# Where weights and x2 tiles wait: spilling eight x2 tiles to DRAM, and one transposed pair, in an eight-core mixer kernel

### What does this kernel compute?

```python
def attn(x):                       # causal running mean over t
    wei = softmax(where(tril == 0, -inf, tril))
    return einsum('ts,bsc->btc', wei, x)

def ffn(x, ...):                   # 64 slots, D = 1024, H = 512, top 8
    slot_mean = S.mean(axis=1)     # S = slot_init
    h = gelu(concat([x, slot_mean]) @ w1 + b1)
    logits = (h @ w2 + b2) / (abs(tau) + 0.1)
    alpha = one_hot(top_k(logits, 8)) * softmax(top_k values)   # [t, 64]
    si = einsum('bts,btd->bsd', alpha, x) / (alpha.sum(1) + 1e-8)
    gi = si @ Wih.T + bih;  gh = S @ Whh.T + bhh
    r, z = sigmoid(i_r + h_r), sigmoid(i_z + h_z)
    n = tanh(i_n + r * h_n)
    S_new = (1 - z) * n + z * S
    q, k, v = S_new @ wq + bq, S_new @ wk + bk, S_new @ wv + bv
    y = layernorm(S_new + softmax(q @ k.T / 16) @ v) * ln_g + ln_b
    return einsum('bts,bsd->btd', alpha, y @ wvp + bvp) @ wo + bo

x = x + layernorm(attn(layernorm(x)))      # gives x2
x = x + layernorm(ffn(layernorm(x)))
```

### Which lines change?

The two tensors in DRAM change: wbf goes, and x2_d comes. The first eight x2 tiles (four pairs) are stored to x2_d in iterations 4 to 7. Groups 3 to 6 of the weights are loaded into the places in sb_x that these pairs leave; groups 0 to 2 go to wsl, 7 to x1b, 8 to 10 to msl, and 11 and 12 to the first two places of wsl after groups 0 and 1. All 13 are loaded by GpSimd's queue, cast on the way. Groups 0 to 6 are loaded within the pipeline. Before the output part, the eight tiles are read back, each pair when its weights have been used and group 12 has landed, and their output tiles come last. xT holds one pair where it held two. ORDER is new, with hidden_a ahead of hidden_b of the same pair. The slot mean, bias rows and tau are put at iteration 0, and const_sum at iteration 2; the gate products are put at the head of iterations 5, 7 and 9.

```diff
-NC = 1
+NSP = 4
-NSL = NW + NC + NMID
 ORDER = [
-    ("sq_c", 0), ("trans", -3), ("make_x1", 1), ("scale2", 0), ("gelu_b", -3), ("weigh", -4),
-    ("gelu_a", -3), ("slot_in", -10), ("cumsum", 1), ("stats", 6), ("evac_t", -3), ("sq_x", -1),
-    ("make_x2", 0), ("logits", -3), ("top", -3), ("make_x3", -2), ("shift", -3), ("sq_c", 1),
-    ("slot_in", -9), ("hidden_b", -2), ("make_x3", -1), ("sq_x", 0), ("scale2", 1), ("stats", 7),
-    ("exps", -3), ("make_x1", 4), ("trans", -2), ("cumsum", 2), ("evac_t", -2), ("hidden_a", -2),
-    ("make_x2", 1),
+    ("make_x2", -1), ("trans", -3), ("logits", -3), ("sq_c", 0), ("slot_in", -10), ("slot_in", -9),
+    ("make_x3", -2), ("evac_t", -3), ("top", -3), ("stats", 6), ("cumsum", 1), ("sq_x", -1),
+    ("scale2", 0), ("hidden_a", -2), ("shift", -3), ("exps", -3), ("sq_c", 1), ("hidden_b", -2),
+    ("make_x3", -1), ("stats", 7), ("gelu_a", -2), ("scale2", 1), ("trans", -2), ("make_x1", 3),
+    ("gelu_b", -2), ("make_x1", 4), ("make_x2", 0), ("cumsum", 2), ("weigh", -3), ("sq_x", 0),
+    ("evac_t", -2),
 ]
...
-    wbf_d = nc.dram_tensor("wbf", [NG, GC, P, D], BF16, kind="Internal").ap()
+    x2_d = nc.dram_tensor("x2", [2 * NSP * P, D], F32, kind="Internal").ap()
...
-        xT = sba("xT", [P, 2 * 8 * 2 * P], BF16)
+        xT = sba("xT", [P, 8 * 2 * P], BF16)
...
-                            kT[j], khA.get(j // 2 - 2), khB.get(j // 2 - 2))
+                            kT[j], khA.get(j // 2 - 1), khB.get(j // 2 - 1))
...
+        def slot_mean():
+            t = DV.put(lambda v: v.tensor_reduce(smf[:], sT[:].rearrange("p (c s) -> p c s", s=NS),
+                                                 axis=AX, op=OP.add), kst)
+            return DV.put(lambda v: v.tensor_scalar(smT[:], smf[:], 1.0 / NS, None, op0=OP.mult), t)
...
-        CAST_AT = {7: (4,), 8: (5,), 11: (6,), 12: (7,), 13: (8,), 14: (10,), 15: (11,)}
+        SPILL_AT = {4: 0, 5: 1, 6: 2, 7: 3}
+        LOAD_AT = {6: (2,), 7: (3,), 8: (4,), 9: (5,), 10: (0, 1), 12: (6,)}
...
+        def pair(p):
+            return sb_x[:, 2 * p * D:2 * (p + 1) * D]
+
         def slot(g):
-            w = g % NSL
-            ten, k = (wsl, w) if w < NW else (x1b, 0) if w == NW else (msl, w - NW - NC)
+            if NW <= g < NW + NSP:
+                return pair(g - NW).bitcast(BF16)
+            ten, k = ((wsl, g) if g < NW else (x1b, 0) if g == 7 else (msl, g - 8) if g < 11 else (wsl, g - 11))
...
-            if i == 1:
+            if i in GATE_AT:
...
+            if i == 0:
+                ksm = slot_mean()
                 kbr = bias_rows()
                 kit = tau_row()
+            if i == 2:
+                kc0 = const_sum()
+                kcr = const_row()
...
+            if i in SPILL_AT:
+                p = SPILL_AT[i]
+                kspill[p] = SP.dma(sem("x2"), lambda e, p=p: e.dma_start(
+                    out=x2_r[:, 2 * p:2 * p + 2, :], in_=pair(p).rearrange("p (j c) -> p j c", c=D)),
+                    kx2[2 * p], kx2[2 * p + 1])
+            for g in LOAD_AT.get(i, ()):
+                p = g - NW
+                free = ((kspill[p], kv[2 * p + 1], kx3[2 * p + 1]) if p >= 0 else
+                        (tt["slots"],) if g < 2 else ())
+                tw[g] = group("wm", slot(g), wmid_d[g], *free)
...
-                tw[NW] = group("wm", slot(NW), wmid_d[NW], kC[NT - 1])
+                tw[7] = group("wm", slot(7), wmid_d[7], kC[NT - 1])
...
-        for g in range(NW + NC, NSL):
-            fetch(g)
-        stream = iter(range(NSL, NG))
+        for g, free in ((8, (last_h,)), (9, (last_h, last_l, last_sqx)), (10, after_ab)):
+            tw[g] = group("w", slot(g), wmid_d[g], *free)
...
         kr = proj(G_R, siT, 0, ksiT, None, kLe[NP - 1])
-        feed(2)
+        for g in (11, 12):
+            tw[g] = group("w", slot(g), wmid_d[g], kuse[GC * (g - 11) + GC - 1])
...
+        for p in range(NSP):
+            k = SP.dma(sem("back"), lambda e, p=p: e.dma_start(
+                out=pair(p).rearrange("p (j c) -> p j c", c=D), in_=x2_r[:, 2 * p:2 * p + 2, :]),
+                kspill[p], kuse[GC * (NW + p) + GC - 1], tw[12])
+            kback[2 * p] = kback[2 * p + 1] = k
...
-        for j in range(NT + 1):
+        turns = list(range(2 * NSP, NT)) + list(range(2 * NSP))
+        for u, j in enumerate(turns):
...
-                    xs(j), R[:], s2[:, j:j + 1], xs(j), op0=OP.mult, op1=OP.add), ks2[j])
+                xs(j), R[:], s2[:, j:j + 1], xs(j), op0=OP.mult, op1=OP.add), ks2[j], kback.get(j))
```

More of the change, by code:

```diff
@@ L132, in _build @@
     out_r = out_d.rearrange("(j p) c -> p j c", p=P)
+    x2_r = x2_d.rearrange("(j p) c -> p j c", p=P)
     def row(ap, n, parts):
@@ L220, in x3s @@
             return x3b[:, (j % NX3) * D:(j % NX3 + 1) * D]
-        xTv = xT[:].rearrange("p (u c t k) -> p u c t k", u=2, t=2, k=P)
+        xTv = xT[:].rearrange("p (c t k) -> p c t k", t=2, k=P)
         xin = {}
@@ L275, in _build @@
         load_whh(0)
-        t = DV.put(lambda v: v.tensor_reduce(smf[:], sT[:].rearrange("p (c s) -> p c s", s=NS),
-                                             axis=AX, op=OP.add), kst)
-        ksm = DV.put(lambda v: v.tensor_scalar(smT[:], smf[:], 1.0 / NS, None, op0=OP.mult), t)
         kst1, kr1, kx1, kC, kq, ks2, kx2, kv, kr3, kx3 = ({} for _ in range(10))
@@ L365, in evac_t @@
         def evac_t(j):
-            kxT[j] = DV.put(lambda v: v.tensor_copy(xTv[:, j // 2 % 2, :, j % 2, :],
+            kxT[j] = DV.put(lambda v: v.tensor_copy(xTv[:, :, j % 2, :],
                                                     XB.rearrange("p (c k) -> p c k", k=P)),
-                            kT[j], khA.get(j // 2 - 2), khB.get(j // 2 - 2))
+                            kT[j], khA.get(j // 2 - 1), khB.get(j // 2 - 1))
         def hidden(i, bank, jcs, out, *need):
@@ L375, in hidden @@
                         ob, w1a[:, dc * H + jc * P:dc * H + (jc + 1) * P],
-                        xT[:, (8 * (i % 2) + dc) * 2 * P:(8 * (i % 2) + dc + 1) * 2 * P], start=(q == 0 and dc == 0), stop=False,
+                        xT[:, dc * 2 * P:(dc + 1) * 2 * P], start=(q == 0 and dc == 0), stop=False,
                         skip_group_check=True), kxT[2 * i], kxT[2 * i + 1], kw1a, *need)
@@ L527, in _build @@
         WHH_AT = {0: 1, 2: 2}
-        CAST_AT = {7: (4,), 8: (5,), 11: (6,), 12: (7,), 13: (8,), 14: (10,), 15: (11,)}
-        kcast = {}
+        SPILL_AT = {4: 0, 5: 1, 6: 2, 7: 3}
+        LOAD_AT = {6: (2,), 7: (3,), 8: (4,), 9: (5,), 10: (0, 1), 12: (6,)}
+        kspill = {}
         GATE_AT = {5: 0, 7: 1, 9: 2}
+        def pair(p):
+            return sb_x[:, 2 * p * D:2 * (p + 1) * D]
         def slot(g):
-            w = g % NSL
-            ten, k = (wsl, w) if w < NW else (x1b, 0) if w == NW else (msl, w - NW - NC)
+            if NW <= g < NW + NSP:
+                return pair(g - NW).bitcast(BF16)
+            ten, k = ((wsl, g) if g < NW else (x1b, 0) if g == 7 else (msl, g - 8) if g < 11 else (wsl, g - 11))
             return ten[:, k * GC * D:(k + 1) * GC * D]
@@ L553, in _build @@
         for i in range(-4, NP + 6):
-            if i == 1:
+            if i in GATE_AT:
+                g = GATE_AT[i]
+                t = gate_h(g, BB, kgB[i - 3])
+                tt["ghB"] = kgh[g]
+                if g < 2:
+                    load_x(24 + 4 * g, 2, t)
+                    load_x(26 + 4 * g, 2, t)
+                else:
+                    tt["slots"] = t
+            if i == 0:
+                ksm = slot_mean()
                 kbr = bias_rows()
                 kit = tau_row()
+            if i == 2:
+                kc0 = const_sum()
+                kcr = const_row()
             if i in WHH_AT:
                 load_whh(WHH_AT[i])
[L559 to L566, removed]
+            if i in SPILL_AT:
[8 more added lines that the diff above has]
+                tw[g] = group("wm", slot(g), wmid_d[g], *free)
             if i == NP:
-                tw[NW] = group("wm", slot(NW), wmid_d[NW], kC[NT - 1])
+                tw[7] = group("wm", slot(7), wmid_d[7], kC[NT - 1])
             if i == NP + 2:
@@ L572, in _build @@
                 busy(16, SPARE, kx2[NT - 2])
-            if i == NP + 4:
                 kdn = weight_sum(range(NT - 4, NT))
             for name, off in ORDER:
-                if name == "hidden_b" and i + off == 0:
-                    kc0 = const_sum()
-                    kcr = const_row()
                 if name == "stats" and 2 * i + 4 < NPAIRED:
@@ L591, in _build @@
                     STAGE[name](n)
[L593 to L601, removed]
         ea.close()
@@ L616, in _build @@
         svT = x1b[:, 4 * D:5 * D]
-        svf = wsl[:, 4 * D:6 * D].bitcast(F32)
+        svf = wsl[:, 8 * D:10 * D].bitcast(F32)
         qd = sbm("qd", [P, 2 * P], BF16)
@@ L626, in _build @@
         last_c = kC[NT - 1]
-        last_h = khA[NP - 1]
+        last_h = khB[NP - 1]
         last_l = kL[NP - 1]
@@ L769, in _build @@
         kqk = kuse[27]
```

(31 more changed lines are left out.)

### Where does the old version spend its time?

One profiled execution on the slowest core, in us unless ns is written; L12 is line 12 of the kernel. 1 busy time (PEld: TensorE's weight loads), 2 busy tenths in 40 slices (PEclk: granted clock), 3 DMA queues, 4 the chain that ended last, 5 costly groups with the idle time before them and its releaser, 6 DMA issues.

```text
span 321.3 us, 5703 instructions; the slowest of 8 cores (304.6 to 321.3 us)
## 1 busy us (share of the span) xinstructions
PE 222.9 (69%) x1784; PEld 130.0 (40%) x1806; DVE 204.0 (63%) x358; ACT 178.3 (55%) x332; POOL 165.4 (51%) x236
## 2 busy tenths in 40 slices
PE   0024566985897997968959988995608975888600
PEld 0001224763674774755747778742303321111000
DVE  0447949799889787798893766344302316999930
ACT  0025461886495896894886987323101027999800
POOL 3464894795676886997777773000000004566500
PEclk9999697999798999997988999999965995555555
DMA  6999999999999999899999999799996002999996
GB/s 157 305 225 180 211 233 243 226 260 233 256 251 201 194 206 171 108 154 148 101 116 110 114 106 114 181 246 250 187 213 220 1 0 119 361 336 345 342 349 242
DMA packets 25312, 64.38 MB, mean 200 GB/s; under 512 B 1942, under 2 KB 2454, under 8 KB 25282
## 3 DMA queue, kind: packets, MB, share of 16 engines
q0 software_dynamic: 11376, 22.22, 50.8%
q1 hardware_dynamic: 13104, 41.23, 40.1%
q10 hardware_dynamic: 802, 0.57, 0.7%
HBM read 69.45 MB, written 24.12 MB: 291 GB/s over the span
## 4 chain that ended last, share of the span: by engine, by line
PE 29%; DVE 22%; ACT 15%; DMA 11%; issue 11%; POOL 6%; DVEq 1%; ACTq 0%; POOLq 0%; SPq 0%
ACT x1b L871 9%; PE R L374 8%; DMA wsl<-wbf 8%; DMA sT<-slotT 3%; DVE bn L288 3%; DVE bn L289 3%; PE R L540 3%; POOL x1b L305 3%; DVE sb_x L339 2%; DVE sb_x L879 2%; PE R L458 2%; DVE db L447 2%; PE R L319 2%; PE R L358 2%; PE R L682 2%
## 5 line engine op out<-in xcount | busy, mean ns | idle before, releaser
L374 PE MATMUL R<-xT,w1a_s 128*128 128x256 bf16 x512 | 66.4, 277 | 0.0
L328 ACT ACTIVATE junk<-R 128x1024 bf16<-128x1024 f32 x32 | 32.6, 1020 | 38.1 <-PE R L324 37.9
L374 PEld LDWEIGHTS R<-xT,w1a_s 128*128 128x128 bf16 x512 | 49.8, 100 | 9.4 <-issue 0.4
L351 POOL TENSOR_SCALAR x3b_s<-sb_x,nm,vr 128x1024 bf16<-128x1024 f32 x32 | 39.2, 1224 | 19.3 <-PE R L458 6.9
L339 DVE SCALAR_TENSOR_TENSOR sb_x<-R,sqs,sb_x 128x1024 f32<-128x1024 f32 x32 | 40.9, 1277 | 10.9 <-POOL sqs L336 10.9
L879 DVE SCALAR_TENSOR_TENSOR sb_x<-R,sqs,sb_x 128x1024 f32<-128x1024 f32 x32 | 38.9, 1284 | 3.3 <-POOL sqs L877 3.3
L305 POOL TENSOR_SCALAR x1b<-sb_x,nm,r 128x1024 bf16<-128x1024 f32 x32 | 39.2, 1228 | 2.8 <-POOL r L299 2.0
L863 PE MATMUL R<-svd,aT 64*128 64x512 bf16 x64 | 29.8, 594 | 11.3 <-DVE sb_x L879 8.7
L343 ACT ACTIVATE junk<-sb_x,nm 128x1024 bf16<-128x1024 f32 x32 | 36.4, 1138 | 0.0
L871 ACT ACTIVATE x1b<-R 128x1024 bf16<-128x1024 f32 x32 | 32.8, 1024 | 5.3 <-PE R L863 2.0
L322 PE MATMUL R<-x1b,cmat 128*128 128x512 bf16 x32 | 14.0, 438 | 27.9 <-POOL x1b L305 27.9
(11 more groups left out here) (152 smaller groups left out, 356.2 us busy)
## 6 DMA issues: line engine op xcount, KB each, us to landing
out<-sb_x SPq DMA_DIRECT2D x32, 512.0 KB, 9.3
sb_x<-x SPq DMA_DIRECT2D x15, 1024.0 KB, 23.5
wbf<-wmid POOLq DMA_DIRECT2D x7, 1024.0 KB, 25.5
sb_x<-whh POOLq DMA_DIRECT2D x4, 1024.0 KB, 55.0
wsl<-wmid POOLq DMA_DIRECT2D x4, 1024.0 KB, 22.7
msl<-wbf SPq DMA_DIRECT2D x4, 1024.0 KB, 9.4
wsl<-whh POOLq DMA_DIRECT2D x2, 1024.0 KB, 66.3
wsl<-wbf SPq DMA_DIRECT2D x2, 1024.0 KB, 20.8
```

The source lines that it names most:

```text
L328: kq[j] = AC.put(lambda a: a.activation(junk[:], RR[j % 2][:], AF.Square, scale=1.0 / 32.0, accum_out=sq[:, j:j + 1]), kC[j], tt.get("junk"))
L351: kx3[j] = PO.put(lambda g: g.tensor_scalar(x3s(j), xs(j), nm[:, j:j + 1], r3[:, j:j + 1], op0=OP.add, op1=OP.mult), t, kx2[j], ksi.get(j ...
L374: PE.quiet(lambda e, jc=jc, dc=dc, ob=ob, q=q: e.matmul(ob, w1a[:, dc * H + jc * P:dc * H + (jc + 1) * P], xT[:, (8 * (i % 2) + dc) * 2 * ...
```

### How fast was the old version?

| what | value |
|---|---|
| median of 3 runs | 323.95 us (321.87 to 324.37) |
| profiled execution, slowest core | 322.88 us, span 321.3 us (core 4) |
| spans of the 8 cores | 304.6 to 321.3 us, mean granted clock 0.855 to 0.878 |
| 40 to 120 us: PE, DVE, ACT, POOL busy | 67.1, 66.3, 55.1, 58.3 of 80 us |
| 120 to 200 us: PE, DVE, ACT, POOL busy | 68.6, 60.0, 63.8, 59.6 of 80 us |
| 216 to 255 us: PE busy; granted clock | 23.8 of 39 us; 1.00, then 0.66 |
| 280 to 321 us: DMA share; GB/s | 0.96; 326 |
| slices from 273 us on: GB/s | 361 336 345 342 349 242 |
| HBM read, written | 69.45 MB, 24.12 MB |

### Faster or slower?

The edit saved 2.7% of the run time.

The changed kernel takes 314.88 us (median, 314.2 to 315.25) against 324.16 us for the kernel before: ratio 0.9725, 95% interval 0.9676 to 0.9774. The slowest core's span fell from 321.3 to 313.7 us. The eight cores ended between 304.6 and 321.3 us before, and end between 306.7 and 313.7 us now. In some executions of any of these kernels the cores of one half of the chip (0 to 3, or 4 to 7) run at a lower granted clock; in the fourth experiment's profile cores 0 to 3 did, so only cores 4 to 7 are read there, and the second experiment's profile is of its slowest execution (314.9 us, the other three 309.6 to 312.3).

The account below looks back on a forecast made before the run. The prediction saw no single engine setting the end: TensorE busiest in the pipeline, then dependent slot arithmetic, then output stores at about 340 GB/s. Its terms: 324 - 7 - 2 + 1 = 316 us, range 308 to 323.

Parts of the forecast that it names:

- The weights in the middle, 7 us: Slot arithmetic: TensorE's 8.17 us wait for a weight group before the second half of wv goes away, counted as 7 us.
- the last group lands at 247 us: Middle: six cast weight groups (7 to 12) need about 46 us from 200 us on, so the last lands about 247.
- The start, 2 us: Start: with the slot mean moved, VectorE's stats begin 3 to 4 us earlier; later waits leave 2 us gained.
- The pipeline, 0 give or take 4: Tile pipeline: new order with one xT pair leaves enough time for the copy; change 0, give or take 4 us.
- hidden: Tile pipeline: four spills of 1 MB add 13 us of DMA time, at no cost to the kernel's time.
- Reading x2 back, 1 us lost: Before the output stores: reading back 4 MB, 13 us, fits mostly between 247 and about 259 us; 1 us lost.
- The way to no gain: Single xT stalls TensorE 0.7 us in each of 16 pairs, reload delays stores 4 us: about 328 us; slower over 1%: 0.11.

Follow-up runs that it names:

- the fourth experiment: The kernel before, with the second half of the wv projection multiplying by group 7's weights again instead of waiting for group 8: 322.11 us, ratio 0.996.
- the second experiment: The changed kernel with the old ORDER, two xT pairs, and constants and gate products where they were before: 311.86 us, ratio 0.957.

### Why was the prediction right, and which of its steps were not?

The prediction was 316 us (308 to 323); measured were 314.88 us. The cause of the measured gain is where the weights wait. With the new places and the spill alone, in the old order, the kernel took 311.9 us (ratio 0.957); with the new order alone, 325.3 us (0.998). The middle of the kernel, from the first slot projection to the first output matmul, fell from 48.7 to 42.3 us in the mean of the cores; the pipeline ahead of it (212.7 and 212.9 us) and the output part (54.1 and 54.4 us) did not change. That the number came out so close is in part luck: two large effects in the pipeline, which the prediction had at nothing, cancelled.

**The weights in the middle, 7 us: right in kind and near in size, wrong in the group and short of the whole cause.** The prediction took TensorE's wait of 8.17 us in front of the second half of the wv projection and counted 7 us for its loss. That wait was for group 8, whose fetch was issued at 214.6 us, when group 1's place came free; the prediction called it group 7, which would go to x1b. Group 8 goes to msl instead, and lands before the slot arithmetic needs it. Measured: 6.4 us in the mean, 9.7 us on core 4.

8.17 us was the longest such wait; seven cores waited 2.4 to 8.2 us and one not at all, 4.6 us in the mean. The rest of the 6.4 us is about what TensorE's matmuls of the middle took less, 33.1 instead of 35.0 us busy in the mean, at a granted clock of 0.96 instead of 0.90, and the prediction did not count that. On core 4 the granted clock was 1.00 up to the wait, 0.68 in it and 0.50 behind it, and the eight matmuls of the second half took 1.92 us where the eight of the first half took 1.05. The stretch behind the wait, in the kernel before (core 4; us, busy and count of PE, PEld, DVE, ACT, POOL, then the granted clock, DMA share, GB/s):

```profile
235.00:255.00 20.00, 13.39 (x53) 5.12 (x56) 4.32 (x11) 1.19 (x2) 0.56 (x1) 0.66 0.60 152
```

In the changed kernel four cores kept a clock of 1.00 through the middle and took 40.3 to 41.9 us for it; the other four had 0.89 to 0.92 and took 43.2 to 45.0 us.

The place was not the only matter. The fetch of 1 MB took 25.8 us while the DMA share stood at 0.86, then 1.01. With only that group's wait removed from the kernel before, its cores ended 4.2 us earlier in the mean, but the kernel took 322.1 us (ratio 0.996, interval 0.992 to 1.001); why the slowest core gained less than the mean stays open. What the change does besides is to have seven groups in SBUF before the middle: windows of the kernel before (core 4),

```profile
190.00:200.00 10.00, 9.11 (x125) 8.24 (x123) 6.73 (x14) 8.29 (x14) 5.85 (x7) 1.00 1.00 117
200.00:216.00 16.00, 15.52 (x195) 10.32 (x193) 5.97 (x18) 4.83 (x6) 0.00 (x0) 1.00 0.86 209
216.00:240.00 24.00, 10.42 (x98) 5.11 (x96) 7.18 (x17) 4.03 (x10) 1.54 (x2) 0.90 1.01 218
```

and of the changed kernel (core 6; same columns):

```profile
190.00:200.00 10.00, 7.37 (x94) 6.46 (x93) 6.72 (x14) 8.45 (x14) 5.93 (x7) 1.00 0.64 107
200.00:216.00 16.00, 15.27 (x198) 10.62 (x202) 5.79 (x17) 4.27 (x5) 2.54 (x4) 1.00 0.54 75
216.00:240.00 24.00, 17.64 (x126) 8.46 (x124) 8.24 (x19) 5.23 (x12) 1.21 (x2) 0.79 1.07 165
```

Ahead of the middle the DMA share fell from 1.00 and 0.86 to 0.64 and 0.54, and from 216 to 240 us 98 matmuls became 126. The forecast that the last group lands at 247 us, from 7.7 us of all DMA engines per cast group, was near: SyncE's first read back of x2, which waits for that group, was issued at 243.8 us.

**The start, 2 us: right there, gone later.** The prediction counted 2 us for moving the slot mean, and with it VectorE's wait for sT, behind the first tiles. Starts of make_x2 on VectorE, core 4 of each kernel, in us:

| tile | before | changed | changed, later loads |
|---|---|---|---|
| 1 | 30.4 | 25.9 | 26.6 |
| 3 | 40.6 | 41.0 | 41.6 |
| 5 | 55.0 | 50.7 | 51.4 |
| 15 | 110.0 | 102.3 | 101.2 |
| 16 | 113.7 | 121.1 | 107.6 |
| 31 | 191.6 | 191.7 | 175.7 |

Tile 1 comes 4.5 us earlier, as the slot mean's wait for sT is gone. Tile 3 is back on the old time: const_sum at the head of iteration 2 waits for w1b, 1.8 us on TensorE, and VectorE waits 5.0 us for const_sum. By tile 5 the gain is there again; at tile 16 it is lost.

**The pipeline, 0 give or take 4: right in the sum, wrong in both terms.** The prediction called the four spills "hidden" and the order neutral. With the loads in later iterations the new order is worth about 10 us: the first slot projection starts at 200.3 us and not at 210.8, and the kernel takes 301.8 us and not 310.9. Put in alone, with the old places, it brings that start from 212.7 to 203.1 us. What the spills cost is not their transfer but who waits for it, and it is about as much. Between tiles 15 and 16 of the table the changed kernel takes 18.8 us, before 3.7 us. GpSimd, which issues the weight loads and also makes x1, x3 and the scales, stands 11.0 to 13.8 us in front of one load, until the spill of tiles 2 and 3 has landed. On core 6 that spill was issued 36.6 us after VectorE had begun tile 3's x2, behind two x tile loads in SyncE's queue that waited for a gate product, and then took 40.24 us. The DMA time of a spill (3.3 us for each MB, estimated from the hardware queue's 40.1% of 321 us for 41.2 MB) was counted rightly as small; its place in SyncE's queue, its latency on full engines, and who waits for it were not counted at all. With the loads of groups 3 to 6 in iterations 9, 11, 12 and 13, and nothing else changed, the kernel took 301.8 us (ratio 0.925, interval 0.919 to 0.931), and the spills still took 44.1 us. In the old order the same later loads brought nothing clear (311.9 and 310.9 us), though GpSimd had waited 9.0 us there. A spill put ahead of the two x tile loads was not tried in the new order. The Trainium skill, in DMA: Bandwidth & Descriptors, section Anatomy of one DMA — SWDGE (gpsimd) path, says that the DMA engines don't wait on semaphores, and that the issuing sequencer does so before it dispatches. The trace agrees: the 13.81 us stand on GpSimd ahead of the issue, and its next instructions wait behind it.

What inside the order brings the 10 us wasn't separated (the list, the single xT pair, the constants, the place of the gate products). One wait that goes away can be named. From 115 to 190 us, on core 4, TensorE waited for alpha in front of slot_in, by the waits of the kernel before (us in total, times, longest):

```profile
PE R L458 <- DVE alpha L450: 8.1, 3, 3.9
```

With the new order and later loads no such wait is among the large ones in 110 to 175 us; the largest in total there is VectorE's:

```profile
DVE sb_x L335 <- POOL sqs L332: 6.3, 3, 2.7
```

**Reading x2 back, 1 us lost: right.** The four loads were issued from 243.8 us on and took 8.9 us in the median, ahead of the first stores at 263.3 us; the output part is 54.4 us, before 54.1.

**The way to no gain**, a stall of 0.7 us in each of 16 pairs from the single xT buffer and a read back that pushes the stores by 4 us instead of 1, didn't occur. (Added to the 316 us these terms give 330 us; the prediction said about 328.) The page of the changed kernel gives TensorE's idle time in front of the hidden matmuls and the transposes (busy, mean ns | idle before, releaser):

```profile
L370 PE MATMUL R<-xT,w1a_s 128*128 128x256 bf16 x512 | 66.0, 278 | 1.1 <-DVE Lb L416 1.1
...
L354 PE MATMUL R<-cmat,x3b_s 128*128 128x128 bf16 x256 | 20.4, 225 | 15.8 <-POOL x3b_s L347 10.9
```

The hidden matmuls wait 1.1 us in all, and 10.9 of the transposes' 15.8 us are GpSimd's one stall. A loss of the feared size did come, from that stall.

### What carries over to other kernels?

An engine that computes and also issues DMAs passes every wait of an issue on to all who need its results. So a load that reuses a place goes into the program at the point where, by the trace, the place is surely free, not where it first might be. When a pipeline is shortened, look at what the stage behind it waits for: as long as transfers set its start, the gain comes back as a wait, and whether a new order seems to work depends on what else is in place: the same order brought nothing with the old places, cost 3 us with the early loads, and brought 9 us with the late ones. A change that moves the sum as forecast can hold two large errors of opposite sign; landmarks in the trace, such as one row per tile, show them.

### What was not expected of the hardware?

A store of 1 MB that costs some 3 us of the DMA engines' time (the estimate above) took 40.2 to 45.6 us from issue to landing while the engines' share stood at 1.0; in the same stretch x tile loads of 1 MB took 34.3 us in the median, up to 44.4 us. At 243.8 us, behind the last weight group, four reads of the same size issued together landed in 8.9 us in the median.
